# Own weights multiply the normed rows and a column of ones; W and the bias are applied once at the end

**Trace summary.** The page is one execution under the profiler, slowest core; times in us unless marked ns, Lnnn a source line. Parts: engine busy times, 40 slices in busy tenths (PEclk is TensorE's granted clock), DMA queues, the critical chain, the costliest instruction groups (busy, mean ns, idle before and its releaser), DMA issues.

```text
span 443.8 us, 7543 instructions; the slowest of 8 cores (440.7 to 443.8 us)
## 1 busy us (share of the span) xinstructions
PE 426.2 (96%) x1914; PEld 331.6 (75%) x1914; DVE 367.8 (83%) x518; ACT 361.3 (81%) x455; POOL 0.8 (0%) x8
## 2 busy tenths in 40 slices
PE   1999999999999999999999999999999999999997
PEld 1545557778888878888877877878778687887896
DVE  1546647898899988999879999999899889899652
ACT  2565657799999979999998898988889889699532
POOL 0000000000000000000000000000000000000000
PEclk9999999999999999999999999999999999999999
DMA  7999999999999999999999989999999999994000
GB/s 202 323 319 339 303 345 326 346 302 344 320 341 317 339 317 338 315 337 335 302 285 292 276 260 299 319 351 325 338 319 339 320 332 313 315 315 181 2 0 25
DMA packets 36185, 128.84 MB, mean 290 GB/s; under 512 B 4272, under 2 KB 4784, under 8 KB 36144
## 3 DMA queue, kind: packets, MB, share of 16 engines
q1 hardware_dynamic: 36144, 128.35, 89.5%
HBM read 128.07 MB, written 0.26 MB: 289 GB/s over the span
## 4 chain that ended last, share of the span: by engine, by line
PE 79%; DMA 10%; DVE 5%; ACT 3%; issue 3%; DVEq 0%; SPq 0%; ACTq 0%
PE ps L907 20%; PE ps L901 19%; PE ps L902 19%; PE ps L894 9%; PE ps L860 6%; DMA raw<-adj_nat 6%; PE ps L922 3%; DMA raw<-adj_t 3%; PE ps L821 2%; PE ps L951 1%; DMA x<-x_in 1%; ACT hi L669 1%; DVE lo_slot L807 1%; DVE own L795 1%; ACT own L584 1%
## 5 line engine op out<-in xcount | busy, mean ns | idle before, releaser
L669 ACT ACTIVATE hi<-raw 128x1024 fp32r<-128x1024 f32 x212 | 217.6, 1051 | 37.9 <-DMA raw<-adj_nat 18.8
L901 PE MATMUL ps<-hi,s_hi 128*128 128x512 f32 x240 | 99.0, 413 | 0.0
L902 PE MATMUL ps<-hi,s_lo 128*128 128x512 f32 x240 | 93.8, 391 | 0.0
L807 DVE TENSOR_TENSOR lo_slot<-raw,hi 128x1024 fp32r<-128x1024 f32 x72 | 87.8, 1220 | 5.5 <-ACT hi L669 4.0
L901 PE MATMUL ps<-hi,node_hi 128*128 128x512 f32 x214 | 88.8, 415 | 0.0
L902 PE MATMUL ps<-hi,node_lo 128*128 128x512 f32 x214 | 83.5, 390 | 0.0
L902 PEld LDWEIGHTS ps<-hi,s_lo 128*128 128x128 f32 x240 | 45.2, 188 | 10.2 <-issue 1.7
L901 PEld LDWEIGHTS ps<-hi,s_hi 128*128 128x128 f32 x240 | 45.1, 188 | 10.2 <-issue 1.7
L807 DVE TENSOR_TENSOR node_lo<-raw,hi 128x1024 fp32r<-128x1024 f32 x35 | 42.7, 1219 | 10.0 <-PE ps L907 7.1
L901 PEld LDWEIGHTS ps<-hi,node_hi 128*128 128x128 f32 x214 | 40.2, 188 | 11.2 <-issue 3.5
L902 PEld LDWEIGHTS ps<-hi,node_lo 128*128 128x128 f32 x214 | 40.2, 188 | 9.9 <-issue 2.4
(11 more groups left out here) (90 smaller groups left out, 555.3 us busy)
## 6 DMA issues: line engine op xcount, KB each, us to landing
raw<-adj_nat SPq DMA_DIRECT2D x128, 512.0 KB, 11.5
raw<-adj_t SPq DMA_DIRECT2D x112, 512.0 KB, 9.3
x<-x_in SPq DMA_DIRECT2D x3, 512.0 KB, 12.4
x<-x_in SPq DMA_DIRECT2D x2, 256.0 KB, 6.2
out<-x SPq DMA_DIRECT2D x2, 128.0 KB, 1.7
w_sb<-w_in SPq DMA_DIRECT2D x1, 64.0 KB, 8.8
b_sb<-b_in SPq DMA_DIRECT2D x1, 64.0 KB, 11.3
ev_sb<-evals SPq DMA_DIRECT2D x1, 16.0 KB, 11.0
```

The costliest lines, as they stand in the source:

```text
L669: nc.scalar.activation(hi_of(u), source(u), ACT.Copy).then_inc(hi_done, 1)
L807: nc.vector.tensor_tensor(lo_of(u), source(u), hi_of(u).bitcast(F32), ALU.subtract).then_inc(lo_done, 1)
L901: nc.tensor.matmul(ps[:, bank, :], still_hi[:, tile, :], moving, start=first, stop=False)
L902: nc.tensor.matmul(ps[:, bank, :], still_lo[:, tile, :], moving, start=False, stop=False)
```

**Old kernel.**

| what | value |
|---|---|
| median of 3 runs (lowest to highest) | 444.39 us (442.55 to 444.41) |
| the profiled execution's own time | 445.29 us |
| its span, slowest core (all cores) | 443.8 us (440.7 to 443.8) |
| TensorE matmul busy | 426.2 us (96%) |
| TensorE weight load busy | 331.6 us (75%) |
| VectorE busy | 367.8 us (83%) |
| ScalarE busy | 361.3 us (81%) |
| bytes moved by DMA, mean rate | 128.84 MB, 290 GB/s |
| chain that ended last | PE 79%, DMA 10%, DVE 5%, ACT 3% |

**Reference program.**

```python
def diffusion(h, evals, adj, t):          # first layer
    x_spec = einsum('nk,nc->kc', adj, h)
    return einsum('nk,kc->nc', adj, exp(-evals * max(t[0], 1e-8))[:, None] * x_spec)

def messages(h, adj, W, B):               # second layer
    msg = h @ W + B
    sens = exp(-(1/adj - 1) ** 2 / 0.5)
    return where(adj < 1, sens, 0) @ msg

h = maximum(layernorm(x), 0);  x = x + diffusion(h, evals, adj, t)
h = maximum(layernorm(x), 0);  return x + messages(h, adj, W, B)
```

**Modification.** Messages of a chunk are no longer made. The ReLU goes into the centring step, which writes the normed rows into `h2`, beside a column of ones. A message unit now holds the own weights still and moves 129 columns of `h2`, into four PSUM banks; the 129th column becomes the row sum of the weights. At the end the sums are copied, turned, copied, multiplied by W and added to `x`, to which the bias times the row sum has been added. All 16 message units are whole, eight of them inside chunks 3 to 6. In pass 2 the split units may also use two more ring slots, 12 in all.

```diff
-MESSAGES_IN = {5: 0, 6: 1, 7: 2}
-SPLIT_PARTS = ((3, 0), (3, 1), (4, 0), (6, 1))
+MESSAGES_IN = {3: 0, 4: 1, 5: 2, 6: 3}
...
+MORE_RAW = 2
+def raw_slots():
+    free_at = [-1] * RAW + [H_END] * MORE_RAW
...
+        fit = range(RAW if is_whole(u) or UNITS[u][0] == SPECTRUM else RAW + MORE_RAW)
+        slot = min(fit, key=lambda k: (free_at[k], k))
...
     if m == LAST:
-        return {step: u + lag for step, lag in LAST_LAGS.items()} | {"hi": None, "lo": None}
+        return {step: u + 2 for step in ("copy", "add", *LN_LAGS, "centre")} | {"turn": u + 1}
...
# ScalarE
-                    centre(CHUNKS + m, rows[:, m % 2], block_of(x, m), ACT.Identity)
-                for m in here(TAIL_AT, "relu", u):
-                    act.wait_ge(h2_turned, m + 1)
-                    nc.scalar.activation(rows[:, m % 2], ps[:, H2_BANK, :]..., ACT.Relu).then_inc(h2t_ready, 1)
+                    centre(CHUNKS + m, block_of(h2, m)[:, :, :C], block_of(x, m), ACT.Relu)
...
+            for half in range(HALVES):
+                act.wait_ge(all_summed, half + 1)
+                nc.scalar.activation(sums_part(half), ps[:, bank:bank + BLOCK // HALVES, :C + 1], ACT.Copy)\
+                    .then_inc(sums_copied, 1)
+            for half in range(HALVES):
+                act.wait_ge(sums_turned, half + 1)
+                nc.scalar.activation(sums_t_part(half), ps[:, SUM_T_BANKS[half], :BANK // HALVES], ACT.Copy)\
+                    .then_inc(sums_t_ready, 1)
# VectorE
-                for m in here(TAIL_AT, "bias", u):
-                    nc.vector.tensor_tensor(messages_of(m), ps[:, MSG_BANK, :]..., b_sb..., ALU.add)
...
+                for i in range(BLOCK // HALVES):
+                    last = nc.vector.scalar_tensor_tensor(out=tiles_of(x, half)[:, i], in0=b_sb[:, :],
+                                                          scalar=sums_part(half)[:, i, C:C + 1],
+                                                          in1=tiles_of(x, half)[:, i], op0=ALU.mult, op1=ALU.add)
# TensorE, a message unit
-                    for half in range(HALVES):
-                        for k, at in tiles:
-                            last = multiply(half, k, messages_of(a)[:, k, :], source(u)[:, at:at + BANK], 0, 1)
+                    for half in range(HALVES):
+                        for k in range(PARTS):
+                            for i in range(count):
+                                tile_at = k * BANK + (half * count + i) * P
+                                last = nc.tensor.matmul(ps[:, SUM_BANK + half * count + i, :C + 1],
+                                                        source(u)[:, tile_at:tile_at + P],
+                                                        h2[:, BLOCK * a + PIECES * b + k, :], ...)
# TensorE, per chunk
-                    turn(H2_BANK, lambda i: rows[:, m % 2, i, :], h2_turned)
-                    for i in range(BLOCK):
-                        last = nc.tensor.matmul(ps[:, MSG_BANK, i * C:(i + 1) * C], rows[:, m % 2, i, :], w_sb[:, :], ...)
# TensorE, at the end, for each half
+                    last = nc.tensor.transpose(ps[:, SUM_T_BANKS[half], i * P:(i + 1) * P],
+                                               sums_part(half)[:, i, :C], ident[:, :])
...
+                    last = nc.tensor.matmul(ps[:, OUT_BANKS[half], i * C:(i + 1) * C],
+                                            sums_t_part(half)[:, i * P:(i + 1) * P], w_sb[:, :], ...)
```

More of the change, by code:

```diff
@@ L89 @@
 OWN_EARLY = [(f, at) for f in (1, 2, 3) for at in (14, 18, 22, 26)]
-MESSAGES_IN = {5: 0, 6: 1, 7: 2}
-SPLIT_PARTS = ((3, 0), (3, 1), (4, 0), (6, 1))
-MESSAGES_SPLIT = sorted({m for m, _ in SPLIT_PARTS})
+MESSAGES_IN = {3: 0, 4: 1, 5: 2, 6: 3}
 UNITS = stream()
@@ L120, in is_whole @@
     kind = UNITS[u][0]
-    return kind == MESSAGE and UNITS[u][1:] not in SPLIT_PARTS or kind == SPECTRUM and UNITS[u][2] in WHOLE_TILES[UNITS[u][1]] or \
+    return kind == MESSAGE or kind == SPECTRUM and UNITS[u][2] in WHOLE_TILES[UNITS[u][1]] or \
         kind == DIFFUSE and UNITS[u][2] in WHOLE_GROUPS
@@ L145 @@
 NTH_LOADED = {u: n for n, u in enumerate(LOADED)}
+MORE_RAW = 2
+def raw_slots():
+    free_at = [-1] * RAW + [H_END] * MORE_RAW
+    user = [None] * (RAW + MORE_RAW)
+    uses = [0] * (RAW + MORE_RAW)
+    slots, before, nth_use = [], [], []
+    for n, u in enumerate(LOADED):
+        fit = range(RAW if is_whole(u) or UNITS[u][0] == SPECTRUM else RAW + MORE_RAW)
+        slot = min(fit, key=lambda k: (free_at[k], k))
+        slots.append(slot)
+        before.append(user[slot])
+        uses[slot] += 1
+        nth_use.append(uses[slot])
+        free_at[slot], user[slot] = u, u
+    return slots, before, nth_use
+RAW_SLOT, RAW_BEFORE, RAW_USE = raw_slots()
 LN_LAGS = {"stats": 0, "aggr": 1, "ln": 5, "exp": 6, "nr1": 7, "nr2": 8, "rstd": 9, "shift": 10}
@@ L169, in spec_at @@
     return steps | ({"hi": u + 10, "lo": u + 10} if f == len(SEGMENTS) - 1 else {"hi": u + 12, "lo": u + 13})
-LAST_LAGS = {"copy": 4, "turn": 1, "add": 4, "stats": 4, "aggr": 4, "ln": 4, "exp": 4, "nr1": 4, "nr2": 4,
-             "rstd": 4, "shift": 4, "centre": 4, "turn_h2": 6, "relu": 7, "msg": 7, "bias": 9}
 def tail_at(m):
@@ L180, in tail_at @@
     if m == LAST:
-        return {step: u + lag for step, lag in LAST_LAGS.items()} | {"hi": None, "lo": None}
+        return {step: u + 2 for step in ("copy", "add", *LN_LAGS, "centre")} | {"turn": u + 1}
     if m in (0, LAST - 1):
[L183 to L192, removed]
+        return {"copy": u + 5, "turn": u + 2, "add": u + 6, "stats": u + 7, "aggr": u + 7, "ln": u + 11, "exp": u + 11,
+                "nr1": u + 11, "nr2": u + 11, "rstd": u + 12, "shift": u + 12, "centre": u + 16}
+    steps = {"copy": u + 5, "turn": u + 3, "add": u + 8, "centre": u + 24}
     return {step: u + 9 + lag for step, lag in LN_LAGS.items()} | steps
@@ L276, in build_program @@
     x = sb("x", [P, TILES, C])
-    node_hi = sb("node_hi", [P, TILES, C], F32R)
-    node_lo = sb("node_lo", [P, TILES, C], F32R)
+    with nc.sbuf_tensor("node_hi", [P, TILES, C], F32R) as node_hi, \
+            nc.sbuf_tensor("node_lo", [P, TILES, C], F32R) as node_lo:
+        pass
+    h2 = sb("h2", [P, TILES, C + 1])
+    more_raw = sb("more_raw", [P, MORE_RAW, UNIT])
+    more_lo = sb("more_lo", [P, LO - 1, UNIT], F32R)
     s_hi = sb("s_hi", [P, TILES - len(WHOLE_K), C], F32R)
@@ L291, in build_program @@
     ident = sb("ident", [P, P])
-    own_msg = sb("own_msg", [P, BLOCK, C])
     w_sb = sb("w_sb", [C, C])
@@ L308, in build_program @@
     ps = ctx.enter_context(nc.psum_tensor("ps", [P, BANKS, BANK], F32))
-    TURN_BANK, H2_BANK, MSG_BANK, MESSAGE_BANKS, OUT_BANKS = 3, 4, 5, (2, 7), (6, 3)
+    TURN_BANK, SUM_BANK, SUM_T_BANKS, OUT_BANKS = 3, 4, (2, 3), (0, 1)
     x_here = [sem(f"x_here{c}") for c in range(CHUNKS)]
@@ L314, in build_program @@
     w_here = sem("w_here")
-    raw_here = [sem(f"raw_here{i}") for i in range(RAW)]
+    raw_here = [sem(f"raw_here{i}") for i in range(RAW + MORE_RAW)]
     own_turned = sem("own_turned")
@@ L343, in build_program @@
     x1_ready = sem("x1_ready")
[L344 to L349, removed]
+    ones_ready = sem("ones_ready")
     mag_done = sem("mag_done")
@@ L356, in build_program @@
     weight_done = sem("weight_done")
-    out_summed = sem("out_summed")
-    out_copied = sem("out_copied")
-    out_turned = sem("out_turned")
+    all_summed = sem("all_summed")
+    sums_copied = sem("sums_copied")
+    sums_turned = sem("sums_turned")
+    sums_t_ready = sem("sums_t_ready")
+    bias_added = sem("bias_added")
+    out_multiplied = sem("out_multiplied")
     out_added = sem("out_added")
@@ L373, in build_program @@
     lo_slots = {False: [lo_slot[:, :], last_tiles(s_hi), last_tiles(s_lo)],
-                True: [lo_slot[:, :], last_tiles(node_hi), last_tiles(node_lo)]}
+                True: [lo_slot[:, :], *(more_lo[:, i, :] for i in range(LO - 1))]}
     assert len(lo_slots[True]) == LO and max(WHOLE_K) < TILES - UNIT // C
@@ L416, in raw_of @@
     def raw_of(u):
-        return raw[:, NTH_LOADED[u] % RAW, :]
+        slot = RAW_SLOT[NTH_LOADED[u]]
+        return raw[:, slot, :] if slot < RAW else more_raw[:, slot - RAW, :]
     def spec_of(f, b):
@@ L468, in wait_source @@
         else:
-            eng.wait_ge(raw_here[NTH_LOADED[u] % RAW], 16 * (NTH_LOADED[u] // RAW + 1))
+            eng.wait_ge(raw_here[RAW_SLOT[NTH_LOADED[u]]], 16 * RAW_USE[NTH_LOADED[u]])
     def wait_hi_slot(eng, u):
@@ L507, in parts_of, with sums_part, sums_t_part @@
         return tensor[:, first:first + end - begin, :]
-    def messages_of(m):
-        return own_msg[:, :, :] if m == 0 else block_of(x, m)
+    def sums_part(half):
+        count = BLOCK // HALVES
+        return rows[:, half].rearrange("p b c -> p (b c)")[:, :count * (C + 1)].rearrange("p (b c) -> p b c", b=count)
+    def sums_t_part(half):
+        width = BANK // HALVES
+        return work[:, half * width:(half + 1) * width]
```

(87 more changed lines are left out.)

**After the run.** Faster: a run takes 0.93% less time than it did.

The changed kernel took 440.36 us (median of 8 runs, 438.82 to 442.23), beside 444.38 us for the kernel before (442.55 to 444.79). The ratio is 0.9907, 95% interval 0.989 to 0.9924: 4.0 us or 0.9% faster. That lies inside the predicted range, 2.4 us above the predicted 438.0 us.

The account below looks back on a forecast made before the run. TensorE was taken to bound pass 2, VectorE and the DMA close behind. The terms -5.6 - 2.9 + 1.1 = -7.4 us, with 1 us of gain taken off for VectorE, gave 438.0 us, range 435.0 to 441.5 us.

Parts of the forecast that it names:

- A new message unit costs 1.85 us: Message units, now 16 records of 129 columns: estimated at 1.85 us each with hand-overs, where a unit took 1.73 us.
- The way to the other side: Message units: at 0.19 us a record a unit costs 3.0 us, kernel ends near 456 us; chance of slower 0.05.
- Behind the last diffusion unit 2.9 us less, and 1.1 us more for the extra copy and product with W: Kernel end: message work falls from 18.2 to 15.3 us; one more copy and matmul pair with hand-overs add 1.1 us.
- the last norm was hidden as forecast: Kernel end: the last chunk's norm is hidden behind six message units, some 11 us.
- The last diffusion unit ends 5.6 us sooner, less 1 us for VectorE: Up to the last diffusion unit: 10.0 us removed, 4.4 us of message units added; 1 us taken off for full VectorE.
- The 5.6 us themselves, as TensorE work of pass 2: Pass 2: TensorE is the bound, so matmuls removed there, net of those added, shorten the span by 5.6 us.
- 1 us off because VectorE is full: Whole sum: 1 us of the gain taken off for places where VectorE is already full.
- Nothing charged to the DMA, since two more slots let it run ahead: Loads: two more ring slots let the DMA run 1 MB further ahead, so no time is charged to it.

**Why the prediction came out right in direction and 2.4 us too low.**

The kernel became 4.0 us faster, 444.38 to 440.36 us, where 6.4 us had been forecast. The cause of the gain is the TensorE work that the change takes out: with the second turn and the W step (and the bias) of each chunk taken out of the kernel before, and nothing moved, it alone was 7.3 us faster. The cause of the shortfall is a side effect of the new tensor of 129-float rows. It moves the tensors behind it by 128 bytes, and every split matmul (one of the three products of a high and a low part) then takes 231 to 232 ns from start to start in place of 228. With 384 unused bytes behind that tensor and 128 more in front of everything, so that the addresses of all tiles share one remainder modulo 512 bytes, and with no other edit, the changed kernel took 435.94 us where it took 440.04 us unpadded in the same comparison: 4.1 us.

- *A new message unit costs 1.85 us.* It measured 1.80 us. The way to the other side, 3.0 us for a unit because of its 16 weight loads, did not occur: a record took 0.112 us, as against 0.111 us in the W step before.
- *Behind the last diffusion unit 2.9 us less, and 1.1 us more for the extra copy and product with W.* Measured on the slowest core of the two profiled runs: 18.4 to 15.2 us, and 3.6 to 4.9 us. Both terms hold within 0.3 us, and the last norm was hidden as forecast.
- *The last diffusion unit ends 5.6 us sooner, less 1 us for VectorE.* This is the term that failed. Over the core medians of the profiled executions the last chunk's sums were copied at 417.0 us in place of 420.1, so 3.1 us sooner. With all tiles at one remainder it was 413.1 us, and 416.9 us for the unpadded kernel of the same comparison: by the unrounded medians 2.4 us came back up to the copy of the first chunk's sums (pass 1, where the change does no work) and 1.5 us in pass 2. The step that failed is that the sum priced only what was removed and added, and let every untouched matmul keep its price. 1362 of them rose by 3.7 ns; that is 5.0 us of TensorE time, of which the measured time shows 4.1 us in the changed kernel. The same shift put into the kernel before cost 0.44% or about 2 us.
- *The 5.6 us themselves, as TensorE work of pass 2.* They hold once the shift is undone. Between the first and the last copy of a chunk's sums the kernel before takes 164.0 us and the changed kernel with all tiles at one remainder 158.0 us, so 6.0 us less. The work alone gives the same: 10.0 us taken out, and 8 x 1.80 - 6 x 1.73 = 4.0 us of message units added.
- *1 us off because VectorE is full.* Between 240 and 280 us VectorE was at 39.68 of 40 us in both kernels, but the 6.0 us above leave nothing for it to have taken. The charge was wrong, and by luck it brought the forecast nearer to the measured time: without the shift the kernel gained 8.8 us in its comparison, 2.4 us more than the 6.4 us forecast. That 438.0 us missed by only 2.4 us is thus in part two errors against each other. Of the 8.8 us, the 6.0 us here and the 1.9 us behind the last copy (21.5 to 19.5 us) are accounted for; the rest is not.
- *Nothing charged to the DMA, since two more slots let it run ahead.* The amount was right, the reason was not. With 384 unused bytes behind the new tensor, the changed kernel was as fast with 10 slots as with 12 (438.26 and 438.62 us). And the loads do limit a part of pass 2: of the 10.0 us taken out of the kernel before in that stretch, only 5.6 us showed, and between 320 and 360 us TensorE made 158 records in place of 179 with the DMA at 330 GB/s before and 332 after. The changed kernel with all tiles at one remainder did not pay this. It is no slower between its first and last copy (158.0 us) than the kernel with the work left out (158.4 us), though it does eight message units there, two more and each dearer, and between 320 and 360 us TensorE was busy for all 40.00 us with the DMA at 329 GB/s. That fits message units in chunks 3 and 4, which need no load, having filled time in which TensorE would have waited for loads; their place was not tried by itself.

The profiled execution of the kernel before took 445.29 us, 0.9 us over its median, so the differences between single executions given here are good to about a microsecond.

The Trainium skill, in "TensorE: Matmul & The Clock Gate", section "Step-by-step: what each phase is for", says that TensorE has two independent SBUF read ports, so that loading the next weights takes no read bandwidth from the running matmul. Every split matmul here has a weight load of its own beside a running matmul, and by that sentence one would expect no price on where their operands lie. The runs show about 228 ns with all operands at one remainder and 231 to 232 ns with mixed ones, and the measurement decides. Whether it is the reads of weights and moving columns that meet is not shown. The Trainium skill's "SBUF — State Buffer", section "Operand start alignment", asks only for a start at a multiple of the element size, and says that its rule is about legality, not speed. Both layouts here obey it, and they differ in speed.

Still open is the mechanism. The runs show that mixed remainders of 384 and 0 modulo 512 bytes are slow and a common one is fast, at 384 and at 0. Other shifts were not tried, nor which pair of operands clashes, nor whether what the other engines read and write beside TensorE has a part in it: the pads moved their tensors too. In both shifted kernels (the changed one, and the kernel before with 128 unused bytes in front of the spectrum tensors) four of the six matmuls of a pass 1 unit read the high part of the unit and both parts of the normed rows at unchanged addresses, and they slowed too. On core 3 of the changed kernel the steps between them went, on average, from 227.9 to 233.6 ns (second to third) and from 228.1 to 229.2 ns (first to second, third to fourth): the cost isn't tied to the matmuls that read a moved tile.

**What to carry to other kernels.**

When an edit changes a tensor's size, compare the start-to-start time of instructions that the edit does not touch, in a stage that it does not touch, before crediting or blaming the edit. Here a pad of 512 bytes in all (4.1 us) was worth nearly as much as the whole redesign (4.0 to 4.7 us in two comparisons). Price a removal from TensorE stage by stage: in the stretch where the loads ran at their limit it gave nothing, and work moved into such a stretch seems to have come nearly free (158.0 us with eight message units, 158.4 us with six and the other work left out).

**What the runs showed of the hardware that was not expected.**

- Split 512-column matmuls, each with a weight load of its own, ran at 227.7 to 228.4 ns from start to start with all operands at one remainder modulo 512 bytes, and at 231.3 to 232.4 ns where part of the tensors lay 128 bytes off. This held on all 8 cores in eight profiled kernels. 128-column transposes (109 ns) and 512-column whole float32 records (429 ns) did not react.
- The fast pace is approached step by step: over all cores of the kernel before, the first split unit behind a break averaged 230.5 ns a matmul, the second 227.5 and the next ones 226.8. With all tiles at remainder 0 it was 230.7, 227.8 and 226.7 ns. In the changed kernel it never came down: 231.4, 231.5 and 231.5 ns.
- Moving rows of 129 floats, at a stride of 516 bytes, cost TensorE nothing to speak of: 112 ns a record for 129 columns, 109 to 111 ns for 128.
- The DMA kept 325 to 336 GB/s with all 8 cores loading, at a share of 0.99 to 1.01 of its time, between 320 and 360 us in three kernels whose TensorE made 152 to 206 records there.
